# An attention and expert layer on eight cores: accumulators copied first and divided later, one turn for 512 rows, other spacing of the filler groups, normed rows written by ScalarE

## The chip, the cores and the metric

The kernel runs on the eight cores of one Trainium2 chip. Each core computes one of the eight sequences alone; they share the chip's memory. The metric is the time of one execution in microseconds on the slowest core. A core has TensorE (matmuls, with a weight load ahead of each), VectorE, ScalarE, GpSimd and SyncE, which work side by side, each in its own order, and are held together by semaphores. DMA queues are fed by SyncE, ScalarE and GpSimd. TensorE writes into PSUM, eight banks of 2 KB for each of 128 partitions; the other engines read it from there ("evict" it).

## The reference

One layer over x of shape (8, 4096, 1024), in float32. `layernorm` here has no weights.

```python
x = x + attn(layernorm(x))      # 16 heads of 64
x = x + ffn(layernorm(x))       # 8 experts, the best one for each row

# attn: q, k, v = x@Wq, x@Wkv; s = q*0.125 @ k^T
# p = exp(s - max) where j <= i, else 0
# out = (p @ v) / (sum(p) + 1e-8); out @ Wo + bo
# ffn: probs = softmax(x@Wr + br); e = argmax(probs)
# out = (relu(x@W1[e] + b1[e]) @ W2[e] + b2[e]) * probs[e]
```

## The kernel before

**Attention.** The work runs over eight head pairs f (two heads at once) and for each over 16 chunks c of 256 query rows. The scores of a chunk are computed in units of two key blocks: chunk c has c + 1 units, so a head pair has 136 units, in all 1088. Two units make a slot; there are 544 of them, 68 in each head pair. In slot s TensorE computes the scores of units 2s+2 and 2s+3 (`qk`, L604), while ScalarE takes the exponential of units 2s and 2s+1 (L754) and TensorE multiplies the probabilities of units 2s-2 and 2s-1 by the values (`pv`, L623). A column of ones beside the values gives the row sums. The scores have two buffers, and three in head pairs 1 to 6; the probabilities have six.

All accumulators of a chunk lie in one PSUM bank. After the last unit of a chunk VectorE runs `normalize` (L803 to L816): it copies the accumulators to SBUF (L809), which frees the bank for the next chunk (`v_acc`), adds the small constant (L811), takes the reciprocal (L812) and multiplies (L815), all at once and in this order. The mask on the diagonal is a VectorE instruction too (L800).

**Filler groups.** Everything else of TensorE is cut in groups and put between the units: X (transposes of a normed 128-row tile), K, Q (8 matmuls of 512 columns) and V (32 of 128) for 512 rows of a head pair, A (turn of the attention output of a chunk, 2 transposes, L668), W (half an output projection of a tile, L676), T (transposes of the second normed tile, L683), R (router) and D (dispatch ranks). Each group writes one PSUM bank and VectorE evicts it (L824 to L869). In head pairs 1 to 6 there is one filler bank (7), as the third score buffer takes the others; in the first and last there are three. In program order VectorE evicts the groups that end in a slot, in the place at which TensorE runs them.

The order is worked out by a planner, `Plan.schedule` (L68 to L221). It holds a queue of groups with deadlines in slots and walks through the slots with its own estimates: ScalarE's time for two units, TensorE's base of a slot, and a budget of filler (0.69 in head pairs 1 to 6) with a carry of up to 0.45. In each slot it takes the first group that is ready by its estimate (`ready`) and whose bank is free (`find_bank`, `bank_t`). A group whose deadline has come is taken whatever the bank, and whole:

```python
bank_t[b] = now + (.75 if pair else 0.0) + spent + (.35 if g.kind == "A" else 1.0)   # L202
if dl <= slot or any(q[0] <= slot for q in queue[:40]):                              # L189
    n = left
```

A turn's deadline is three slots after its chunk's last unit (L91).

**Layer norms.** VectorE takes statistics of a tile (`stats`, L784 to L787); GpSimd makes `rstd` (a power) and `nmr`, and then writes the normed row itself (`norm`, L522 to L526), for tiles 8 to 31 of the first norm and for all 32 of the second. The first eight tiles of the first norm are written by ScalarE (L745). The second norm's row and the gate (the reciprocal of the softmax sum, written by `gate` beside the row, L885) are stored together in `r_hbm` by SyncE (`store_xn2`, L488 to L491), twelve tiles behind the loads; eight places hold normed rows. GpSimd also adds the output bias to x (L572) in the last head pair.

**End of the first stage.** When the last W group is evicted, ScalarE issues twelve loads of 1 MB of expert weights (L773, L775; three more at L768). VectorE's `dispatch` makes the token table `tidx` (L920). SyncE waits until all rows have landed; then the experts' stage gathers rows by `tidx` (L1005). That stage is not in the diff.

## Time and profile before

| | us |
|---|---|
| median of 3 runs | 2213.67 (2203.48 to 2214.2) |
| the profiled execution, its time | 2217.7 |
| its span, core 1 (the slowest) | 2216.1 |
| spans of the eight cores | 2132.4 to 2216.1 |

| core 1, from : to | us | TensorE busy | ScalarE busy |
|---|---|---|---|
| first head pair 45.2 : 273.4 | 228.2 | 179.9 | 133.1 |
| head pairs 1 to 6 273.4 : 1192.7 | 919.3 | 780.9 | 750.7 |
| last head pair 1192.7 : 1461.5 | 268.8 | 228.9 | 129.3 |
| to the last W 1461.5 : 1487.1 | 25.6 | 19.5 | 0.2 |
| to the end of the stage 1487.1 : 1546.0 | 58.9 | 7.6 | 0.2 |
| experts 1546.0 : 2216.1 | 670.1 | 595.5 | 178.5 |

The head pairs are cut at the start of their first exponential. "Busy" is the time in which an engine worked; "idle before" a group of instructions is the time in which its engine stood still just ahead of them, with what ended it behind an arrow. PE is TensorE, DVE is VectorE, ACT is ScalarE, POOL is GpSimd, SP is SyncE; a small q is the part of an engine that issues DMAs. L668 is line 668 of the kernel before. PEclk is the share of TensorE's full clock that was granted.

### The profile page before, as it was taken

How to read it: one execution, taken by the hardware profiler on the slowest of the kernel's cores; microseconds unless marked ns; L12 is line 12 of the kernel's file. 1: busy time of each engine (PE TensorE's matmuls, PEld its weight loads, DVE VectorE, ACT ScalarE, POOL GpSimd, SP SyncE). 2: the span in 40 equal slices, each digit the busy share in tenths (PEclk: the TensorE clock that was granted, in tenths of full speed). 3: DMA queues.
4: the chain of work that ended last, by engine and by line, in shares of the span. 5: the costliest groups of instructions: out<-in, count | busy, mean ns of one | idle time of the engine just before them, and what ended most of it. 6: DMA issues, size and time to landing. Idle time of an engine off the chain costs nothing. (4 is left out here: it accounts for less than half of the span.)

```text
span 2216.1 us, 61094 instructions; the slowest of 8 cores (2132.4 to 2216.1 us)
## 1 busy us (share of the span) xinstructions
PE 1821.5 (82%) x24056; PEld 1195.4 (54%) x24056; DVE 751.4 (34%) x1729; ACT 1198.0 (54%) x1730; POOL 553.0 (25%) x636
## 2 busy tenths in 40 slices
PE   2679978888888789788898788861897988999998
PEld 1445545555555455455555444431665665776665
DVE  3664232232332332323323676772121211221211
ACT  2248878878789689788796444420222222322232
POOL 2340000000000000000000445532443443444442
PEclk8689999999999999999998899995898998999999
DMA  7212046446466365475451445569257293573620
GB/s 184 90 62 36 10 74 92 78 65 97 76 88 89 62 100 81 71 96 78 71 85 26 137 139 171 159 217 282 83 228 237 73 337 128 207 259 110 230 81 25
DMA packets 83875, 266.77 MB, mean 120 GB/s; under 512 B 32657, under 2 KB 32785, under 8 KB 77970
## 3 DMA queue, kind: packets, MB, share of 16 engines
q0 software_dynamic: 60992, 185.54, 37.7%
q1 hardware_dynamic: 20306, 60.56, 8.5%
q10 hardware_dynamic: 2304, 16.78, 2.7%
q8 instruction: 203, 3.33, 0.6%
q14 instruction: 70, 0.57, 0.1%
HBM read 581.78 MB, written 112.74 MB: 313 GB/s over the span
## 5 line engine op out<-in xcount | busy, mean ns | idle before, releaser
L754 ACT ACTIVATE arena<-PS 128x1024 bf16<-128x1024 f32 (+1 forms) x1088 | 1007.1, 1005 | 417.7 <-PE PS L604 413.0
L1117 ACT ACTIVATE arena<-PS,arena 128x128 bf16<-128x128 f32 x624 | 177.3, 370 | 462.1 <-PE PS L1090 376.4
L623 PE MATMUL PS<-arena 128*128 128x65 bf16 x8448 | 380.9, 197 | 53.0 <-DVE acc_sb L809 43.2
L623 PEld LDWEIGHTS PS<-arena 128*128 128x128 bf16 x8448 | 311.2, 99 | 188.3 <-issue 181.3
L604 PE MATMUL PS<-arena 64*128 64x256 bf16 (+1 forms) x4352 | 353.8, 277 | 24.3 <-ACT arena L754 12.6
L1090 PE MATMUL PS<-arena 128*128 128x128 bf16 x4992 | 307.4, 222 | 34.0 <-issue 28.2
L1090 PEld LDWEIGHTS PS<-arena 128*128 128x128 bf16 x4992 | 290.3, 99 | 57.0 <-issue 46.4
L652 PE MATMUL PS<-arena 128*128 128x512 bf16 x1024 | 284.8, 399 | 33.2 <-DVE arena L831 16.8
L1104 PE MATMUL PS<-arena 128*128 128x512 bf16 x1248 | 280.9, 384 | 0.0
L535 POOL DMA_DIRECT2D w_bf<-w_l x128 | 66.1, 517 | 839.8 <-ACT arena L754 839.8
L604 PEld LDWEIGHTS PS<-arena 64*128 64x128 bf16 x4352 | 164.8, 96 | 176.3 <-issue 135.4
L1016 POOL DMA_INDIRECT arena<-w_bf,widx x156 | 156.0, 1000 | 305.1 <-PE PS L1104 170.3
L1104 PEld LDWEIGHTS PS<-arena 128*128 128x128 bf16 x1248 | 121.8, 99 | 142.0 <-issue 6.9
L652 PEld LDWEIGHTS PS<-arena 128*128 128x128 bf16 x1024 | 86.9, 101 | 110.5 <-issue 59.3
L661 PE MATMUL PS<-arena 128*128 128x128 bf16 x2048 | 143.4, 221 | 1.8 <-DVE arena L829 0.9
L676 PE MATMUL PS<-arena 128*128 128x512 bf16 x512 | 133.5, 402 | 13.0 <-DVE arena L843 6.6
L1142 DVE SCALAR_TENSOR_TENSOR arena<-PS,arena 128x512 f32<-128x512 f32 x78 | 55.0, 747 | 257.8 <-PE PS L1104 251.5
L661 PEld LDWEIGHTS PS<-arena 128*128 128x128 bf16 x2048 | 119.8, 99 | 5.9 <-issue 5.1
L1124 DVE COPY arena<-PS 128x1024 bf16<-128x1024 bf16 x39 | 27.0, 692 | 276.0 <-PE PS L1074 268.9
L809 DVE COPY acc_sb<-PS 128x260 f32<-128x260 f32 x128 | 54.8, 428 | 140.9 <-PE PS L623 140.0
L668 PE MATMUL PS<-ident_s,arena 128*128 128x128 bf16 x256 | 36.4, 225 | 73.4 <-DVE arena L831 29.0
L829 DVE CAST arena<-PS 128x512 bf16<-128x512 f32 x64 | 44.2, 691 | 154.4 <-PE PS L652 148.8
(108 smaller groups left out, 1179.0 us busy)
## 6 DMA issues: line engine op xcount, KB each, us to landing
w_bf<-w_l POOLq DMA_DIRECT2D x128, 512.0 KB, 6.0
arena<-x_in SPq DMA_DIRECT2D x64, 512.0 KB, 5.0
r_hbm<-arena SPq DMA_DIRECT2D x32, 512.0 KB, 4.1
arena<-w_bf ACTq DMA_DIRECT2D x16, 1024.0 KB, 23.7
r_hbm<-arena SPq DMA_DIRECT2D x32, 256.5 KB, 6.5
arena<-wqkv_l POOLq DMA_DIRECT2D x8, 768.0 KB, 10.0
arena<-w_bf,widx POOLq DMA_INDIRECT x156
arena<-wo POOLq DMA_DIRECT2D x1, 1280.0 KB, 11.3
```

What stands on the lines that cost most here:

```text
L535: G.dma_start(w_tab(j)[e, j % 2, :, half * 2048:half * 2048 + 2048], src[e, j % 2, :, half * 2048:half * 2048 + 2048]).then_inc(d_cv[k % 4 ...
L604: mm = T.matmul(S_ps[:, plan.sbuf[u], h, at:at + w], k_f[n.f % 2][hp, kb * 128:kb * 128 + 128], q_f[hp, n.c * 256 + q0:n.c * 256 + q0 + w] ...
L623: mm = T.matmul(PV_ps[:, h, q0 // 128 + qb, :], p_sb[:, u % 6, h, at + qb * 128:at + qb * 128 + 128], v_f[n.f % 2][:, kb, h, :], start=sta ...
L652: mm = T.matmul(out, w_f[g.f % 2][:, w0 + dc * 128:w0 + dc * 128 + 128], xnT[:, g.c * 4096 + dc * 512:g.c * 4096 + dc * 512 + 512], start= ...
L661: mm = T.matmul(out[:, t * 128:t * 128 + 128], xnT[:, o:o + 128], w_f[g.f % 2][:, 2048 + dc * 128:2048 + dc * 128 + 128], start=dc == 0, s ...
L676: mm = T.matmul(out, attnT[:, o:o + 128], wo_at(fc)[:, g.half * 512:g.half * 512 + 512], start=fc == 0, stop=fc == 7)
L754: A.activation(p_sb[:, u % 6, :, 0:w], S_ps[:, plan.sbuf[u], :, 0:w], AF.Exp, scale=DH ** -0.5).then_inc(a_exp, 1)
L1016: G.indirect_dma_start(pair[b][j], None, w_rows(j), IndirectOffsetOnAxis(widx[:, tile_of(s):tile_of(s) + 1], 0), element_offset=j % 2 * 12 ...
L1090: mm = T.matmul(PS[:, o:o + 128], slot[b][j][:, dc * 512 + i * 128:dc * 512 + i * 128 + 128], xT[s % 2][:, dc * 128:dc * 128 + 128], start ...
L1104: mm = T.matmul(PS[:, 2048 + half * 512:2560 + half * 512], h_sb[:, hc, :], slot[b][4 + hc // 4][:, o:o + 512], start=hc == 0, stop=hc == 15)
L1117: re = A.activation(h_sb[:, hc, :], PS[:, hc * 128:hc * 128 + 128], AF.Relu, bias=bias[b][:, hc:hc + 1])
L1142: V.scalar_tensor_tensor(out_sb[s % 2][:, sl], PS[:, 2048 + half * 512:2560 + half * 512], gate_row(s), x2_row(s)[:, sl], ALU.mult, ALU.ad ...
```

## The change

- `normalize` becomes `keep_sums` (the copy) and `divide` (the rest). The copy stays where it was. The division waits in `pending`: it runs in the next slot, after that slot's evictions, or ahead of the next copy.
- A turn (A) takes two chunks, 512 rows, with four transposes; in the last head pair it remains one chunk, two transposes. `attn_tm` holds four chunks instead of two.
- In the planner a turn is ready 3.2 after its chunk (1.8 before) and due eight slots after it (three before). A bank is taken as free 1.2 after a group (1.0) and 0.7 after a turn (0.35). The budget in head pairs 1 to 6 is 0.8 (0.69). T is ready 6.0 after W (9.0).
- GpSimd makes the scales alone; ScalarE writes all normed rows, behind its exponentials of a slot that the planner gives: the slot before the transposes for the first norm, two slots after the tile's last W for the second.
- A normed row is stored four tiles behind the loads, without its gate. The gates are kept in `gate_sb` and stored by themselves, 512 values of 4 bytes for each 512 rows, the last three groups of them at the end of SyncE's order.
- Some small tiles move into the arena.

```diff
-            steps, cost = {... "A": (2, .056),
+            steps, cost = {... "A": (2 if f == 7 else 4, .056),
...
-            for c in range(NC):
-
-                r = NC * f + c + 2
+            for c in range(NG):
+
+                r = NC * f + 2 * c + 4
                 after = last[r // NC, r % NC] // 2 if r < 8 * NC else nu
-                add(min(last[f, c] // 2 + 3, after), "A", f, c)
+                for half in range(2 if f == 7 else 1):
+                    add(min(last[f, 2 * c + 1] // 2 + 8, after), "A", f, c, 0, half)
...
-                budget = (.95, .69, .69, .69, .69, .69, .69, 2.05)[f] + carry
+                budget = (.95, .8, .8, .8, .8, .8, .8, 2.05)[f] + carry
...
-                    bank_t[b] = now + (.75 if pair else 0.0) + spent + (.35 if g.kind == "A" else 1.0)
+                    bank_t[b] = now + (.75 if pair else 0.0) + spent + (.7 if g.kind == "A" else 1.2)
...
+            def store_gates(c):
+                S.wait_ge(v_gate, c + 1)
+                S.dma_start(r_hbm[c * 512:(c + 1) * 512, 1536:1537].rearrange("(t p) o -> p t o", p=128),
+                            gate_sb[:, 4 * c:4 * c + 4].unsqueeze(2),
+                            allow_slow_non_contiguous=True).then_inc(d_gate, 16)
...
-                if i >= 12:
-                    store_xn2(i - 12)
+                if i >= 4:
+                    store_xn2(i - 4)
+                if i >= 12 and i % 4 == 0:
+                    store_gates(i // 4 - 3)
...
+            def norm_row(i):
+                k = i % 8
+                A.wait_ge(g_rs2, i + 1)
+                if i >= 8:
+                    A.wait_ge(p_grp, ev("T", 7, (i - 8) // 4, i % 4))
+                    A.wait_ge(d_xn2[k], 16 * (i // 8))
+                A.activation(xn2(i), x2(i), AF.Identity, bias=nmr[:, k:k + 1], scale=rstd[:, k:k + 1]).then_inc(a_xn2, 1)
+
+            at_slot = defaultdict(list)
+            for s in range(plan.n_slots):
+                for i in plan.s1[s]:
+                    at_slot[max(s, plan.begin["X", 0, i // 4, i % 4, 0] - 1)].append((norm_tile, i))
+            for i in range(NT):
+                at_slot[plan.done["W", 7, i // 4, i % 4, 1] + 2].append((norm_row, i))
...
+                        if pending:
+                            divide(pending.pop())
...
                     if u is not None and units[u].last:
-                        normalize(units[u])
+                        if pending:
+                            divide(pending.pop())
+                        keep_sums(units[u])
+                        pending.append(units[u])
```

## Rows read from the trace of the kernel before

**Rows 1.** The page: each engine's busy time, share of the span, instructions.

```profile
PE 1821.5 (82%) x24056; PEld 1195.4 (54%) x24056; DVE 751.4 (34%) x1729; ACT 1198.0 (54%) x1730; POOL 553.0 (25%) x636
```

**Rows 2.** Stretches: length, each engine's busy time (instructions), PEclk, DMA share, GB/s.

```profile
45.20:273.40 228.20, 179.92 (x2398) 115.17 (x2394) 114.49 (x267) 133.06 (x141) 53.02 (x82) 0.86 0.19 52
273.40:1192.70 919.30, 780.92 (x12120) 498.24 (x12121) 275.97 (x721) 750.65 (x818) 69.61 (x134) 0.96 0.54 80
1192.70:1461.50 268.80, 228.93 (x2669) 130.84 (x2670) 182.34 (x434) 129.28 (x143) 122.36 (x108) 0.93 0.46 140
...
1487.10:1546.00 58.90, 7.63 (x104) 6.41 (x104) 18.51 (x74) 0.23 (x1) 8.00 (x12) 0.53 0.96 277
```

**Rows 3.** TensorE's waits from 273.4 to 1192.7: total us, times, longest.

```profile
PE PS L668 <- DVE arena L831: 27.7, 23, 1.7
PE PS L668 <- DVE arena L827: 25.6, 24, 1.2
...
PE PS L668 <- DVE arena L829: 12.7, 12, 1.1
```

**Rows 4.** Groups of instructions from 273.4 to 1192.7: busy, mean ns, idle before.

```profile
L754 ACT ACTIVATE arena<-PS 128x1024 bf16<-128x1024 f32 (+1 forms) x818 | 752.4, 1007 | 168.6 <-PE PS L604 165.0
L623 PE MATMUL PS<-arena 128*128 128x65 bf16 x6339 | 284.3, 196 | 25.9 <-DVE acc_sb L809 17.1 <-issue 6.8 <-ACT arena L754 1.5
L604 PE MATMUL PS<-arena 64*128 64x256 bf16 x3268 | 262.3, 275 | 15.4 <-ACT arena L754 9.1 <-issue 6.1
...
L652 PE MATMUL PS<-arena 128*128 128x512 bf16 x768 | 214.1, 394 | 26.2 <-DVE arena L831 16.8 <-DVE arena L834 8.1 <-DVE arena L827 1.2
```

**Rows 5.** Instructions in order of time: one projection group's end and the turn.

```profile
748.10 0.69 DVE L827 CAST arena<-PS 128x512 bf16<-128x512 f32 x1 [1.11 <-PE PS L652]
749.05 0.27 PE L668 MATMUL PS<-ident_s,arena 128*128 128x128 bf16 x2 [1.05 <-DVE arena L827]
```

**Rows 6.** The two engines that write normed rows, whole span, as in rows 4.

```profile
L526 POOL TENSOR_SCALAR arena<-arena,rstd,nmr 128x1024 bf16<-128x1024 f32 x56 | 66.6, 1189 | 10.0 <-POOL nmr L524 9.6 <-DVE veps L787 0.4
...
L745 ACT ACTIVATE arena<-arena,nmr,rstd 128x1024 bf16<-128x1024 f32 x8 | 9.7, 1238 | 4.9 <-POOL nmr L548 4.9
```

**Rows 7.** The last head pair: waits of TensorE, and single instructions.

```profile
PE PS L623 <- DVE acc_sb L809: 13.2, 6, 5.3
PE PS L676 <- DVE arena L843: 6.3, 2, 4.4
...
1233.48 9.43 POOL L572 TENSOR_TENSOR arena<-arena 128x1024 f32<-128x1024 f32 x4 [70.24 <-DMA arena<-x_in]
1236.53 1.88 DVE L800 TENSOR_TENSOR arena<-arena,tri_s 128x512 bf16<-128x512 bf16 x1
```

**Rows 8.** The stage's end in order of time.

```profile
1487.16 2.62 ACTq L773 DMA_DIRECT2D arena<-w_bf  x4
1487.63 37.07 SPq L491 DMA_DIRECT2D r_hbm<-arena  x12
1489.82 10.80 ACTq L775 DMA_DIRECT2D arena<-w_bf  x8
1499.59 0.55 POOL L523 TENSOR_TENSOR rstd<-veps,mhalf 128x1 f32<-128x1 f32 x1 [21.83 <-DMA r_hbm<-arena]
1505.26 0.55 POOL L523 TENSOR_TENSOR rstd<-veps,mhalf 128x1 f32<-128x1 f32 x1 [3.32 <-DMA r_hbm<-arena]
...
1516.52 0.69 PE L683 MATMUL PS<-ident_s,arena 128*128 128x128 bf16 x5 [3.25 <-POOL arena L526]
1535.36 0.18 DVE L920 TENSOR_SCALAR tidx<-arena 128x39 int32<-128x39 f32 x1
1547.09 1.11 POOL L1005 DMA_INDIRECT arena<-r_hbm,tidx  x1 [30.72 <-issue]
```

**Rows 9.** DMA queues from 1487 to 1546: packets, MB, share of 16 engines.

```profile
q10 hardware_dynamic: 1728, 12.58, 79.1%
q1 hardware_dynamic: 1872, 3.68, 16.3%
```

More of the change, by code:

```diff
@@ L7 @@
 from contextlib import ExitStack
-from collections import namedtuple
+from collections import defaultdict, namedtuple
 F32 = mybir.dt.float32
@@ L182, in schedule @@
                     self.index[pick[2][:5]] = len(self.groups)
+                    self.begin[pick[2][:5]] = slot
                     self.bank_prev.append(bank_g.get(b))
@@ L329, in stage_att @@
         wo_lo = at(192.25, 10)
-        attn_tm = at(202.25, 1).rearrange("p (b t h d) -> p b t h d", b=2, t=2, h=2)
+        attn_tm = at(202.25, 2).rearrange("p (t h d) -> p t h d", t=8, h=2)
         zero_sb = at(192.25, 8)
@@ L520, in gpsimd_prog, with scales @@
             G.dma_start(w_f[1], wqkv_l[1]).then_inc(d_w[1], 16)
-            def norm(k, src, dst, done):
+            def scales(k, done):
                 g_then(G, G.tensor_tensor(rstd[:, k:k + 1], veps[:, k:k + 1], mhalf[:], ALU.pow))
-                g_then(G, G.tensor_scalar(nmr[:, k:k + 1], mv[:, k, 0:1], rstd[:, k:k + 1], -1.0,
-                                          ALU.mult, ALU.mult))
-                G.tensor_scalar(dst, src, rstd[:, k:k + 1], nmr[:, k:k + 1], ALU.mult, ALU.add).then_inc(done, 1)
+                G.tensor_scalar(nmr[:, k:k + 1], mv[:, k, 0:1], rstd[:, k:k + 1], -1.0,
+                                ALU.mult, ALU.mult).then_inc(done, 1)
             def convert(k):
@@ L541, in gpsimd_prog @@
                 if i >= 8:
-                    G.wait_ge(p_grp, ev("X", 0, (i - 8) // 4, i % 4))
-                k = i % 8
-                if i >= 8:
-                    norm(k, x1(i), xn1(i), g_xn)
-                else:
-                    g_then(G, G.tensor_tensor(rstd[:, k:k + 1], veps[:, k:k + 1], mhalf[:], ALU.pow))
-                    G.tensor_scalar(nmr[:, k:k + 1], mv[:, k, 0:1], rstd[:, k:k + 1], -1.0,
-                                    ALU.mult, ALU.mult).then_inc(g_rs, 1)
+                    normed(G, i - 8)
+                scales(i % 8, g_rs)
             G.wait_ge(d_z, 16)
@@ L577, in gpsimd_prog @@
                 G.wait_ge(v_s2, i + 1)
-                if i >= 4:
-                    G.wait_ge(p_grp, ev("T", 7, (i - 4) // 4, i % 4))
-                    if i >= 8:
-                        G.wait_ge(d_xn2[i % 8], 16 * (i // 8))
-                norm(i % 8, x2(i), xn2(i), g_xn2)
+                if i >= 8:
+                    G.wait_ge(a_xn2, i - 7)
+                scales(i % 8, g_rs2)
                 if i + 4 < NT:
@@ L680, in filler @@
                     if lo == 0:
-                        T.wait_ge(g_xn2, tile + 1)
+                        T.wait_ge(a_xn2, tile + 1)
                     for dc in range(lo, hi):
@@ L775, in scalar_prog @@
                         A.dma_start(slot_b[j], w_piece(j, 4)).then_inc(d_pre[1, j], 16)
+                for norm, i in at_slot[s]:
+                    norm(i)
                 for c in range(NG):
@@ L840, in evict @@
                         V.wait_ge(d_x2[g.t], 16 * g.c)
-                        V.wait_ge(g_xn2, tile - 3)
+                        V.wait_ge(a_xn2, tile - 3)
                     sl = slice(g.half * 512, g.half * 512 + 512)
@@ L883, in gate @@
                 then_chain(V, V.tensor_reduce(den_sb[:], pe_sb[:], AX.X, ALU.add))
-                for t in range(4):
-                    r = V.reciprocal(xn2g(4 * c + t)[:, 1024:1026].bitcast(F32), den_sb[:, t:t + 1])
-                r.then_inc(v_gate, 1)
+                V.reciprocal(gate_sb[:, 4 * c:4 * c + 4], den_sb[:]).then_inc(v_gate, 1)
             def dispatch():
```

102 lines of the change are left out of this document (56 added, 46 removed).

## The prediction

> **What bounds the kernel now.** I read the page's first lines, then the stretches of the program, then TensorE's waits in each stretch, then single places in order of time. Of the span of 2216.1 us TensorE is busy for 1821.5 and ScalarE for 1198.0 [rows 1]. Five stretches matter [rows 2]. In the first head pair (45 to 273 us) TensorE is busy 179.9 of 228.2. In the six middle head pairs (273 to 1193) it is busy 780.9 of 919.3, ScalarE 750.7. In the last head pair (1193 to 1461) it is busy 228.9 of 268.8. From 1487.1 to 1546.0 it does 7.6 us of work in 58.9, while the DMA engines are at 0.96. The experts' stage, 670.1 us, is not in the diff.
>
> In the middle stretch TensorE idles 138.4 us, and its waits add up to most of that: 66.0 us (59 waits) of a turn of the attention output (L668) behind the eviction of a projection group [rows 3], 26.1 us of a projection group (L652) behind an eviction, 17.1 us on the accumulator copy, 9.1 us on ScalarE, some 13 us of "issue" [rows 4]. ScalarE's 168.6 us of idle time is nearly all a wait for TensorE's scores (165.0) [rows 4]. So TensorE sets the pace there, and each of its waits counts. One place shows the commonest: a K group has ended, its cast starts at 748.10, takes 0.69, and the turn starts at 749.05 after 1.05 us of idle TensorE [rows 5]. There is one filler bank in this stretch, and the turn was put in the slot in which the projection group before it ended, as its deadline (three slots after the chunk) left no choice.
>
> **Middle head pairs.** The change turns two chunks at once (48 groups in place of 96), gives them a deadline eight slots after the later chunk, and lets the planner reuse a bank 1.2 us after a projection group (1.0 before) and 0.7 after a turn (0.35). A turn, or a projection group behind an eviction, is then started only when the bank should be free. What goes is 66.0 + 26.1 = 92.1 us. The turns' matmuls stay (192, on each side). I leave 5 us of these waits, as each group still meets its bank and a Vector instruction can be in the way.
>
> What comes late next is ScalarE. A slot is two units. Their exps are 1.007 each [rows 4], 2.01 a slot in full slots. TensorE's part is 8 score matmuls at 262.3/3268 = 0.080 and 16 value matmuls at 284.3/6339 = 0.045, 1.36 together [rows 4], beside the filler. The work is constant, but it is spread less evenly: by the diff's numbers (0.8 a slot plus up to 0.45 carried) a K or Q group begins with up to six matmuls where 0.69 gave five, and when a group ends late in a slot the next slot stays empty. A matmul of these is 214.1/768 = 0.279 [rows 4]. Six give 1.36 + 1.67 = 3.03 us, against 2.01 of exps. The extra matmul costs at most 96 x 0.28 = 27 us, and an empty slot at most 2.01 - 1.36 = 0.65, once for each of 48 K/Q/V trios, 31 us. Both are paid only where the third score buffer (one unit ahead, 1.0 us) doesn't even them out. The rows are nearer to "evened out": in 919 us TensorE waited for ScalarE's buffers only 9.1 us [rows 4]. With 87 us gone TensorE's 832 us stand against ScalarE's 751, so it remains the slower of the two on the whole. I take 17 of the 58. Net: 92 - 5 - 17 = **70 us less**; ends 31 (all 58 paid, and three more) and 100 (nothing paid, and 8 us from the clock, which is 0.96 here, 1.00 being full [rows 2]).
>
> **Accumulator copy ahead, division later.** The copy that frees the accumulator already stood ahead of the division. What moves are the add, the reciprocal and the product, which now stand behind the next slot's evictions. The 17.1 us of waits [rows 4] are the copy itself and a handoff, and stay. An eviction in the same slot comes about 1.2 us earlier; it was seldom what TensorE waited for. Counted in the 92. The division delays nothing: turns wait 3.2 us by plan, attn_tm has four places.
>
> **First head pair.** 24 tiles that GpSimd normed (1.19 each) are normed by ScalarE, 1.24 each by its first eight tiles [rows 6], 30 us in all. ScalarE has 95 us idle there [rows 2]; the place is after the exps of the slot before the transpose. GpSimd's path shortens by as much as ScalarE's grows. I take 0; ends -6 and +12 (half a microsecond held for each tile).
>
> **Last head pair.** TensorE is idle 39.9 us [rows 2]: 13.2 for the copy, 6.3 for an eviction ahead of W groups, the rest in small waits [rows 7]. The worst copy (5.3 us) is late because a W eviction waited for GpSimd's bias adds (9.43 for four) and a mask took 1.88 us beside them [rows 7]; those bias adds stay. GpSimd loses 32 norms of 1.19, and so as many collisions. Against that, ScalarE's norm stands in order before the next exps, two slots after the tile's W. That slot is 268.8/68 = 3.95 us long; statistics and scales need some 5 us from the W (an estimate: an eviction, two statistics and two scales with handoffs, each at about GpSimd's 0.55 [rows 8] or a row's 1.19 [rows 6]), so a short hold is likely, on an engine idle for half of this stretch. On SyncE's queue a row's store now stands before the load of the next x tile, and waits for the norm; the load has four tiles of lead, which covers it. If it did not, W groups would wait some 5 us each. Net **-3**; ends -12 and +15.
>
> **The tail.** After the last W the store of normed rows 20 to 27 stands behind the gates and in a full DMA queue; GpSimd waits 21.83 us for a row's place, then 3.32, then twice about 2 (two of the four such rows stand), and the last transposes start at 1516.5 [rows 8]. From there it is 19.0 us to the token table (1535.5). The stage ends when the last stores land: SyncE's last is issued by 1524.7, and the gather starts at 1547.1 [rows 8]. Between, twelve 1 MB weight pieces fill the engines: 79.1% of 16 engines for 59 us on ScalarE's queue, 16.3% on SyncE's [rows 9].
>
> With the change rows are stored when normed, without a gate, so the places are free. The last row's norm stands behind ScalarE's issue of the twelve pieces, which ends 13.4 us after the last W (1487.2 to 1500.6) [rows 8]. Last transpose: 13.4 + 1.24 + 0.2 = 14.8 after the last W, where it was 29.4. Token table at 33.8 in place of 48.3. The end of the stage gains less. The twelve pieces still need 0.791 x 59 = 46.7 us of the engines. The gates are now stores of 512 four-byte elements, 32 for each engine, and three of them are issued last. If each takes a turn with one of the weights' 12 x 128 packets (0.791 x 59 x 16 / 1536 = 0.49 us), 96 turns last until the weights are through: end at 46.7 + 3 or so, 50 in place of 58.9, 9 us less. If they pass quickly, the token table decides: 34, 25 less. If each small element costs as much as SyncE's packets do, 0.163 x 59 x 16 / 1872 = 0.08 us, 8 us come back and nothing is gained. I take **-10**; ends -25 and 0.
>
> The Trainium skill, "DMA: Bandwidth & Descriptors", section "Queues, rings and completion order", says that an engine changes between queues at packet boundaries, a packet being several descriptors. The landings (GpSimd starts a row 5.7 us after the one before [rows 8], about the 46.7 / 12 = 3.9 us of a weight piece and a store) agree with either; by that rule, with a gate store's 32 elements in a packet or two, the result is the quick end. The same page's "Specifications" says that transfers under 512 B are a read-modify-write; by it the slow end, 0, would be the case. No row here shows a 4-byte store.
>
> **Sum.** On the profiled run, 2217.7 us (span 2216.1), 4.0 above the median of 2213.67: -70 + 0 - 3 - 10 = -83. From the median: **2131**.
>
> **Rivals.**
> - The stalls go but lumps starve ScalarE, all 58 us, and the tail gives nothing: -31 - 3 = -34, about 2180. For it: slots of 3.03 against 2.01. Against it: 9.1 us of buffer waits. Chance 0.16.
> - The tail comes early as well (quick gates, by the page's rule): -70 - 3 - 25 = -98, 2116, inside the forecast's own range; a chance of 0.2 within it. With the full 100 in the middle it goes below 2095: 0.06.
> - The plan doesn't space them: empty slots put it behind its deadlines, and whole groups are forced into one slot on a busy bank as before. Then 92 stays and 10 is gained: 2204, or nothing. For it: by hand a trio takes seven slots and its turn one, of the 68/8 = 8.5 there are, which is tight; against it: it fits. Chance 0.08.
> - **The other side:** ScalarE is in order, so 56 norms (24 and 32) hold the exps behind statistics, scales and the twelve issues. Last head pair and first have two score buffers, so a held exp holds TensorE. Price: if the mean hold that reaches TensorE is 1.5 us, 56 x 1.5 = 84 takes the gain; at 2.5 us the time is 2270. For it: 5 us of chain against 3.95 of slot. Against it: about half of ScalarE idle in both stretches. Chance 0.1.
>
> Forecast 0.6, own range 2105 to 2165. A difference under 0.5% (11 us) is what a measurement here can't tell from none. Faster: 0.6 + 0.16 + 0.06 = 0.82; same 0.08; slower 0.1. The range for 8 in 10 runs from 2095 to 2188.
>
> **What would show it.** In the middle stretch, L668's waits behind evictions fall from 66 to under 8 us, and the stretch from 919 to about 849, with "L604 <- ACT" rising from 9 to perhaps 25. If that stretch is over 885, the lumps are the cause, if TensorE's waits for VectorE stay, the spacing. ScalarE's wait on L754's scores near the norms, or TensorE's wait on the exps in the first and last head pair over 30 us, would show the other side. In the tail the last transpose should come 15 us after the last W and the gather about 50. It is wrong if the middle stretch keeps its length.

## The result: 2100.48 us, and where it came from

The changed kernel takes 2100.48 us (median of four runs, 2082.83 to 2111.21); the kernel before, on the same chip, 2213.5. The ratio is 0.9492, 95% interval 0.9421 to 0.9563. Forecast were 2131 with a range from 2095 to 2188: the direction and the range hold, but the time lies 31 us under the forecast and 5 under the likeliest case's own range. Some executions of any of these kernels are some per cent longer, with a lower granted clock on the cores of one die, so every median below is of the other executions (how many stands beside it), and the experts' means of e4 and e9 are left out, as their profiled executions were of that kind. The profiled run took 2111.2, its span is 2109.7, and its slowest core is again core 1. The page of the kernel after, first engine by engine:

```profile
PE 1796.0 (85%) x24056; PEld 1182.9 (56%) x24056; DVE 723.1 (34%) x1649; ACT 1257.2 (60%) x1786; POOL 486.8 (23%) x580
```

TensorE executes the 24056 matmuls of [rows 1] in 25.5 us less; ScalarE has the 56 norms more that GpSimd has less. The stretches, cut at the same events as [rows 2] (first exponential, first of the middle pairs, first of the last pair, last exponential, last W, gather, end; rows 2 cut at 1546.0, 1.1 us ahead of the gather at 1547.1 [rows 8], and the differences below go by the gather):

```profile
42.30:261.40 219.10, 178.38 (x2398) 114.16 (x2396) 111.09 (x258) 159.56 (x164) 25.22 (x59) 0.89 0.20 55
261.40:1090.80 829.40, 759.84 (x12103) 489.29 (x12100) 263.14 (x673) 748.74 (x816) 69.60 (x134) 0.99 0.62 89
1090.80:1357.90 267.10, 227.77 (x2682) 130.71 (x2683) 172.39 (x423) 157.54 (x169) 91.81 (x82) 0.95 0.48 146
1357.90:1384.70 26.80, 19.67 (x188) 10.98 (x185) 20.45 (x60) 6.32 (x6) 8.70 (x12) 1.00 0.86 278
1384.70:1430.30 45.60, 5.61 (x88) 4.87 (x88) 16.11 (x58) 1.47 (x2) 0.86 (x3) 0.50 0.92 295
1430.30:2109.70 679.40, 594.16 (x6552) 427.20 (x6552) 128.55 (x156) 177.38 (x625) 280.80 (x273) 0.96 0.48 165
```

On core 1 the first exponential comes 2.9 us sooner, then -9.1, **-89.9**, -1.7, +1.2 (to the last W), -14.4 (to the gather) and +10.4 in the experts' stage: -106.4 of one execution against the other. The middle stretch decides. TensorE's waits there:

```profile
PE PS L623 <- DVE acc_sb L831: 27.6, 46, 1.2
PE PS L604 <- ACT arena L774: 13.9, 59, 0.4
PE PS L623 <- issue: 10.4, 7, 3.8
PE PS L661 <- issue: 6.7, 3, 4.9
...
PE PS L669 <- DVE arena L858: 1.1, 1, 1.1
PE PS L652 <- DVE arena L863: 1.0, 5, 0.2
```

L669 is the turn (L668 before), and L854 to L863 are the evictions. Of the 92.1 us that turns and projections waited for evictions [rows 3, 4], 1.1 + 1.0 = 2.1 are left. The stretch fell by 89.9 for another reason than that these two numbers agree, though. TensorE's idle time fell from 138.4 to 829.40 - 759.84 = 69.6, by 68.8, since the wait for the accumulator copy rose from 17.1 to 27.6, ScalarE's from 9.1 to 13.9, and "issue" from some 13 to 23.4. The other 21.1 us are busy time: as many matmuls took 780.92 before and 759.84 after, at a mean granted clock of 0.96 and 0.99. In the records of this stretch the clock stands at one of its two levels, 2.4 or 1.2 GHz, so a mean under 1 is a share of time at 1.2. On core 1 it fell to 1.2 GHz eleven times in the middle of the kernel before, for 71.7 us in all, and five times, for 23.9, in the kernel after. Half of the 47.8 us between them, times TensorE's busy share of 0.85, is an estimate of 20 us, close to the 21.1. All sixteen falls began during a wait of TensorE of 0.85 us or more, or shortly behind one (3.1 us at most). Such times, taken with those 3.1 us, make up 41% of the stretch before (91 waits) and 14% after (27), so this is hardly chance, but it is a coincidence in time and not an experiment. The groups say it per matmul:

```profile
L774 ACT ACTIVATE arena<-PS 128x1024 bf16<-128x1024 f32 (+1 forms) x816 | 748.9, 1009 | 81.2 <-PE PS L604 77.3 <-issue 0.2
L623 PE MATMUL PS<-arena 128*128 128x65 bf16 x6339 | 280.2, 195 | 38.2 <-DVE acc_sb L831 27.6 <-issue 10.4
L652 PE MATMUL PS<-arena 128*128 128x512 bf16 x768 | 202.6, 387 | 1.5 <-DVE arena L863 1.0 <-issue 0.5
```

The 768 projection matmuls alone went from 214.1 us to 202.6 [rows 4]. ScalarE's wait for scores, 165.0 before, is 77.3: it is now busy 748.74 of 829.40, and the two engines are nearly even.

The tail, in order of time:

```profile
1387.09 9.97 ACTq L795 DMA_DIRECT2D arena<-w_bf  x8
1387.97 0.27 POOL L533 TENSOR_SCALAR nmr<-mv,rstd 128x1 f32<-128x1 f32 x1 [0.17 <-POOL rstd L532]
1397.27 1.24 ACT L757 ACTIVATE arena<-arena,nmr,rstd 128x1024 bf16<-128x1024 f32 x1 [14.49 <-issue]
1398.65 1.01 PE L684 MATMUL PS<-ident_s,arena 128*128 128x128 bf16 x8 [12.12 <-ACT arena L757]
1398.99 5.66 SPq L496 DMA_DIRECT2D r_hbm<-arena  x3
1417.54 0.18 DVE L946 TENSOR_SCALAR tidx<-arena 128x39 int32<-128x39 f32 x1
1430.26 1.10 POOL L1038 DMA_INDIRECT arena<-r_hbm,tidx  x1 [42.02 <-issue]
```

GpSimd no longer waits for a row's place (21.83 us in [rows 8]); the last norm has its scales at 1388.2 and stands behind ScalarE's issue of the weights until 1397.3. The last W ends at 1384.7, so the last transpose comes 14.0 us after it, the token table 33.0, the gather 45.6. SyncE issues the three gate stores last (L496), and the last of them lands at 1428.3, 0.4 us after the last weight piece (1427.9).

### The profile page after: what moved, and what is told of

Same layout as the page of the kernel before. It is cut to its first block and busy times, and to the rows that moved or that the text cites. A ratio compares the mean times of both kernels' runs of the same rounds, so it can differ in the third digit from the quotient of the medians.

```text
span 2109.7 us, 60873 instructions; the slowest of 8 cores (2053.9 to 2109.7 us)
## 1 busy us (share of the span) xinstructions
PE 1796.0 (85%) x24056; PEld 1182.9 (56%) x24056; DVE 723.1 (34%) x1649; ACT 1257.2 (60%) x1786; POOL 486.8 (23%) x580
## 5 line engine op out<-in xcount | busy, mean ns | idle before, releaser
L623 PE MATMUL PS<-arena 128*128 128x65 bf16 x8448 | 376.2, 196 | 56.2 <-DVE acc_sb L831 45.1
L604 PE MATMUL PS<-arena 64*128 64x256 bf16 (+1 forms) x4352 | 358.1, 272 | 49.2 <-ACT arena L774 37.4
L604 PEld LDWEIGHTS PS<-arena 64*128 64x128 bf16 x4352 | 160.2, 95 | 225.2 <-issue 193.6
L652 PE MATMUL PS<-arena 128*128 128x512 bf16 x1024 | 273.9, 394 | 5.6 <-DVE arena L851 4.1
L1137 PE MATMUL PS<-arena 128*128 128x512 bf16 x1248 | 278.1, 381 | 0.0
L661 PE MATMUL PS<-arena 128*128 128x128 bf16 x2048 | 137.7, 221 | 6.7 <-issue 6.7
L677 PE MATMUL PS<-arena 128*128 128x512 bf16 x512 | 128.0, 390 | 16.4 <-DVE arena L871 8.3
L652 PEld LDWEIGHTS PS<-arena 128*128 128x128 bf16 x1024 | 86.8, 101 | 81.3 <-issue 23.1
L661 PEld LDWEIGHTS PS<-arena 128*128 128x128 bf16 x2048 | 118.5, 99 | 13.1 <-issue 11.4
L574 POOL TENSOR_TENSOR arena<-arena 128x1024 f32<-128x1024 f32 x32 | 75.5, 2362 | 124.3 <-DMA arena<-x_in 124.3
```

Of the source, the lines that this page charges most:

```text
L574: G.tensor_tensor(x7(i), x7(i), bo_sb, ALU.add).then_inc(g_xb, 1)
L604: mm = T.matmul(S_ps[:, plan.sbuf[u], h, at:at + w], k_f[n.f % 2][hp, kb * 128:kb * 128 + 128], q_f[hp, n.c * 256 + q0:n.c * 256 + q0 + w] ...
L623: mm = T.matmul(PV_ps[:, h, q0 // 128 + qb, :], p_sb[:, u % 6, h, at + qb * 128:at + qb * 128 + 128], v_f[n.f % 2][:, kb, h, :], start=sta ...
L652: mm = T.matmul(out, w_f[g.f % 2][:, w0 + dc * 128:w0 + dc * 128 + 128], xnT[:, g.c * 4096 + dc * 512:g.c * 4096 + dc * 512 + 512], start= ...
L661: mm = T.matmul(out[:, t * 128:t * 128 + 128], xnT[:, o:o + 128], w_f[g.f % 2][:, 2048 + dc * 128:2048 + dc * 128 + 128], start=dc == 0, s ...
L677: mm = T.matmul(out, attnT[:, o:o + 128], wo_at(fc)[:, g.half * 512:g.half * 512 + 512], start=fc == 0, stop=fc == 7)
```

## The experiments

The theory: a turn's deadline three slots after its chunk forced it into the slot in which a projection group had just ended, and the late deadline is what removes the waits. The rivals: the larger spacing numbers do it; halving the number of turns does it; the early copy and late division do it. For the tail: gate stores that take turns with the weights, against a tail bound by the weights themselves.

The stages of all kernels, as means of the eight cores of each profiled execution, in us ("to last W" adds the first three columns behind the first head pair):

| kernel | first pair | middle | last pair | last exp to W | to last W | W to gather | experts | median (runs) |
|---|---|---|---|---|---|---|---|---|
| before | 227.3 | 916.5 | 270.2 | 25.0 | 1211.7 | 58.8 | 637.4 | 2213.5 (4) |
| e4_norms_only | 232.2 | 915.6 | 271.4 | 23.4 | 1210.4 | 48.2 | - | 2214.3 (8) |
| e1_spacing_only | 222.2 | 893.1 | 270.4 | 18.7 | 1182.2 | 49.1 | 642.0 | 2168.0 (1) |
| e9_deadline_only | 218.9 | 858.3 | 263.2 | 45.4 | 1166.9 | 54.6 | - | 2154.5 (3) |
| e12_small_at_once | 223.5 | 866.1 | 257.4 | 48.0 | 1171.5 | 46.5 | 644.1 | 2155.9 (3) |
| e7_late_small_turns | 218.4 | 820.0 | 256.2 | 48.7 | 1124.9 | 48.0 | 637.5 | 2113.3 (4) |
| e3_divide_at_once | 220.7 | 836.3 | 264.8 | 27.4 | 1128.5 | 49.8 | 637.4 | 2121.4 (2) |
| change (after) | 218.4 | 825.1 | 263.1 | 27.3 | 1115.5 | 49.3 | 650.0 | 2100.5 (4) |
| change, again (e10) | 218.4 | 820.5 | 264.5 | 28.3 | 1113.3 | 48.4 | 639.2 | 2093.4 (4) |
| e2_old_spacing | 218.2 | 820.4 | 265.7 | 21.6 | 1107.7 | 48.4 | 642.1 | 2102.1 (3) |
| e5_gates_early | 218.4 | 817.9 | 263.6 | 26.8 | 1108.3 | 44.6 | 639.5 | 2116.7 (4) |
| e6_norm_first | 218.2 | 816.1 | 262.1 | 27.8 | 1106.0 | 38.9 | 646.2 | 2089.7 (3) |
| e8_best | 218.5 | 816.0 | 262.6 | 21.6 | 1100.2 | 36.1 | 649.5 | 2088.1 (5) |
| e8 again (e11) | 218.3 | 816.5 | 263.4 | 21.8 | 1101.7 | 35.9 | 650.1 | 2082.8 (5) |

The experts' stage has the same code everywhere, and its mean moved from 639.2 to 650.0 between two executions of the change itself. So the medians of the whole kernel carry some 10 us that no part of the change explains; the stages are the sharper measure. How sharp, the table shows as well: four kernels have the change's order up to the last W (change, e10, e5, e6) and need 1106.0 to 1115.5 us for it, mean 1110.8; three have e2's (e2, e8, e11) and need 1100.2 to 1107.7, mean 1103.2. Two or three comparable runs stand behind e2, e3 and e12, too few to rank them by the median alone.

Three things weren't run: the late division under the old deadline, the 512-row turn with the old spacing and the division at once, and the 512-row turn with the old deadline.

**e4_norms_only.** The kernel before, with ScalarE's norms and the gates stored by themselves:

```diff
-            def norm(k, src, dst, done):          # GpSimd
+            def norm_row(i):                       # ScalarE, two slots behind the tile's last W
...
-                T.wait_ge(g_xn2, tile + 1)
+                T.wait_ge(a_xn2, tile + 1)
```

> The kernel before with the norm part alone: ScalarE writes the normed rows, rows stored without the gate, gates stored as 4-byte elements, T ready 6.0 after W. Turns, spacing and division as before. Theory (the norm part gives the first head pair's gain and the tail's): first head pair 228 to about 220 us, middle stretch unchanged at 919, the stretch from the last W to the gather 60 to about 46, in all about 2190. Rival (the first head pair's gain comes from the planner, and the tail's from TensorE being earlier): first head pair stays at 228, total 2200 to 2213. Second rival: GpSimd and VectorE collide less, and the last head pair gains 10 or more, total under 2185.

Measured: 2214.27 us (eight runs), ratio 1.0012 (0.9969 to 1.0054). The tail loses 10.6 us, the first head pair grows by 4.9, which neither theory had, the middle stays. So the tail's gain belongs to this part, and the first head pair's gain doesn't. TensorE's waits in the first head pair of this kernel show the price of the norms there:

```profile
PE PS L644 <- ACT arena L747: 14.0, 8, 3.7
```

Transposes of normed tiles (L644; L645 before) wait 14.0 us for ScalarE; the kernel before has 5.7 for ScalarE and 4.3 for GpSimd at that place.

**e1_spacing_only.** e4 with the two planner numbers of the change, turns and deadline as before:

```diff
-                budget = (.95, .69, .69, .69, .69, .69, .69, 2.05)[f] + carry
+                budget = (.95, .8, .8, .8, .8, .8, .8, 2.05)[f] + carry
...
-                ... + (.35 if g.kind == "A" else 1.0)
+                ... + (.7 if g.kind == "A" else 1.2)
```

> The norm part, and of the planner's changes only the bank spacing (0.7 and 1.2) and the budget of 0.8; turns stay at 256 rows with a deadline three slots after the chunk. Theory (what made TensorE wait was the forced turn, so that the spacing alone does little): by the planner's own lists 47 groups still start behind another in one slot and bank (55 before), so about 50 of the 92 us of waits stay, while the lumps (55 empty slots) come: middle stretch 919 to about 885. Rival (the spacing does it): middle stretch about 830, as in the changed kernel.

Measured: 2167.98 us (one run, so no ratio); its slowest core spans 2166.4. The middle falls by only 22.5 against e4. TensorE's waits in it (core 1; L667 is the turn):

```profile
PE PS L667 <- DVE arena L851: 17.5, 16, 1.4
PE PS L667 <- DVE arena L847: 17.4, 16, 1.4
PE PS L667 <- DVE arena L849: 16.3, 15, 1.4
```

51.2 us of turns behind evictions are still there. So a turn that its deadline forces is still forced under the new spacing.

**e2_old_spacing.** The other way round: the change, with the old spacing and budget.

> The changed kernel with the spacing of before (0.35 and 1.0) and the budget of 0.69; turns of 512 rows and their late deadlines stay. By the planner's lists 3 groups start behind another in one slot and bank, and no slot is empty. Theory (larger, later turns do it): the middle stretch stays at 829 plus or minus 12, and TensorE's waits behind evictions are under 30 us. Rival (the spacing does it): the waits of groups that start in the slot after (26 us in the kernel before) grow, the middle stretch is 870 or more, total 2140 or more. A third view (lumps cost 16 to 58 us, as the prediction had it): without empty slots it is faster than the changed kernel, middle stretch under 815.

Measured: 2102.13 us (three runs), ratio 0.9506 (0.9429 to 0.9582), as the change. The middle is 4.7 us shorter, which is within what the change's own order varies by (816.1 to 825.1). The last W comes 5.7 us sooner after the last exponential, and that isn't (21.6 to 21.8 with this order, 26.8 to 28.3 with the change's): in the order that the kernel writes out, 32 of the 512 W matmuls stand behind the last slot, where the change has 59. So with late turns and the late division the new spacing and budget give nothing; they cost 7.6 us to the last W, by the means above. TensorE's waits in its middle stretch:

```profile
PE PS L623 <- issue: 13.0, 9, 3.7
PE PS L623 <- DVE acc_sb L831: 12.7, 27, 1.7
...
PE PS L604 <- ACT arena L774: 2.0, 7, 0.3
```

With the smaller budget the copy costs 12.7 in place of 27.6 and ScalarE 2.0 in place of 13.9, and the other executions of both orders repeat it within 3 us. So the lumps are there. Most of it doesn't show in the length of the middle: the waits behind evictions are back at some 10 us, and this order does 80 more matmuls of the last pair's projections there (64 V, 8 K, 8 Q).

**e9_deadline_only.** One number of the kernel before:

```diff
-                add(min(last[f, c] // 2 + 3, after), "A", f, c)
+                add(min(last[f, c] // 2 + 8, after), "A", f, c)
```

> The kernel before with one number changed: a turn's deadline is eight slots behind its chunk in place of three (still not later than its place in attn_tm allows). Everything else is as before: turns of 256 rows, division at once, old spacing and budget, GpSimd's norms, gates with the rows. In the written order this leaves 8 groups begun behind another one on the same bank in one slot, where there were 55. Theory (the forced deadline made the waits): the middle stretch falls from 919 to 830 to 850 us (the rest of the change's gain there is the deferred division, 11 us), the first head pair loses up to 10 us too, the last pair and the tail stay as before (about 60 us from the last W to the gather), in all 2125 to 2145. Rival (the number of turns, or the four places of attn_tm, matter too): the middle stretch stays over 870, about 2170.

Measured: 2154.47 us (three runs), ratio 0.9699 (0.963 to 0.9769). The number alone gives 58 us in the middle and 8.4 in the first head pair, and so is one of the two large parts. But the expectation was missed by 9 us or more. The middle is at 858.3, and the last W comes 45.4 us after the last exponential in place of 25.0. In the order that the kernel writes out, work of the last pair has slipped: 40 and 41 K and Q matmuls (24 and 24 before) and 192 V matmuls (99) now stand in the last pair's slots, and 103 W matmuls behind the last slot (56). The true gain to the last W is 45. What keeps the middle long, on core 3:

```profile
PE PS L623 <- DVE acc_sb L809: 19.4, 38, 0.9
PE PS L652 <- DVE arena L834: 10.3, 8, 1.6
...
PE PS L668 <- DVE arena L831: 6.9, 7, 1.9
PE PS L668 <- DVE arena L827: 5.5, 4, 1.7
```

The turns' waits behind evictions are fewer than in [rows 3] (7 for 23, 4 for 24), but each is as long, 1.0 to 1.4 us where an eviction takes 0.69. Another, of L652, is 10.3 us for 8.

**e7_late_small_turns** and **e12_small_at_once.** e7 is e2 with 256-row turns in all pairs and the late deadline; e12 is e7 with the division right behind the copy.

```diff
-                for half in range(2 if f == 7 else 1):
+                for half in range(2):
...
 # e12 alone:
-                        if pending:
-                            divide(pending.pop())
                         keep_sums(units[u])
-                        pending.append(units[u])
+                        divide(units[u])
```

> The kernel with the old spacing and budget (the last one that kept the whole gain), but a turn again for each chunk of 256 rows, 96 groups of two transposes; only their deadline is the late one, eight slots behind the later chunk of a pair. Theory: what made the 92 us of waits was the deadline of three slots, which left the plan no other slot than the one in which a projection group had just ended. Then the late deadline alone does it: the middle stretch stays at 820 to 835 us, TensorE's waits in turns behind evictions under 10 us, and the kernel takes about 2110. Rival: half as many handovers of the one bank is what did it. Then 48 of 96 waits come back, about half of the 66 us and some clock with it: a middle stretch of 860 to 880, about 2150.

> The late deadline with turns of 256 rows as before, but the division again right behind the accumulator copy. From the first middle exponential to the last W the kernel before takes 1212 us (mean of cores), the deadline alone 1167, and the late small turns with the division deferred and four places in attn_tm 1125. 42 us lie between the last two, and at 512-row turns the deferral was worth 13. Theory A: evictions that wait behind the division cost more when there are twice as many turns; then this kernel takes 1155 to 1167 over that stretch and 2140 to 2150 in all. Theory B: the deferral is worth its 13 us here as well and the rest is the second pair of places and the norms; then 1135 to 1142 and 2120 to 2130.

Measured: e7 2113.29 us (four runs), ratio 0.9523 (0.946 to 0.9587); e12 2155.94 (three runs), ratio 0.9713 (0.9593 to 0.9834). e7 keeps the middle at 820.0, as its first theory said, yet part of that is the work that has slipped behind it as in e9: on core 1 TensorE is busy 746.16 us there, 14 less than in e2 (760.22). To the last W it needs 17 us more than e2: that is what halving the number of turns is worth. It isn't saved in the middle (820.0 and 820.4) but behind the last exponential (48.7 and 21.6), where e7 has 99 W matmuls left and e2 has 32; so it is what larger turns leave room for in the written order.

e12 is the surprise. 46.6 us to the last W come back when the division isn't deferred, slightly more than theory A's 42, and e12 (1171.5) stands where e9 does (1166.9). So the second pair of places in attn_tm, the norms, and the later `ready` and deadline of a pair's first turn together gave nothing there. The stretches of the middle, first e7, then e12, both on core 1 with the same 12002 matmuls:

```profile
258.50:1074.80 816.30, 746.16 (x12002) 482.77 (x12003) 264.32 (x714) 745.50 (x817) 69.59 (x134) 0.99 0.63 90
```

```profile
264.30:1122.50 858.20, 762.61 (x12002) 491.63 (x12003) 268.47 (x714) 747.47 (x817) 69.61 (x134) 0.97 0.59 86
```

TensorE's waits in e12 (L669 the turn, L652 and L661 projections, L604 scores):

```profile
PE PS L623 <- DVE acc_sb L831: 19.6, 33, 1.6
PE PS L669 <- DVE arena L863: 12.3, 9, 2.0
...
PE PS L652 <- DVE arena L854: 7.9, 6, 1.3
```

Of the 41.9 us between them, 16.5 are busy time at another clock and 25.4 are idle time. The add, reciprocal and product take 0.17 + 0.18 + 0.43 us and wait for one another; an eviction that should free TensorE's bank stands behind them. One place, where the add had started at 273.14:

```profile
273.77 0.43 DVE L841 TENSOR_TENSOR arena<-acc_sb,li_sb 128x256 bf16<-128x256 f32 x1 [0.17 <-DVE li_sb L837]
274.11 0.69 DVE L858 CAST arena<-PS 128x512 bf16<-128x512 f32 x1
275.06 0.27 PE L669 MATMUL PS<-ident_s,arena 128*128 128x128 bf16 x2 [1.95 <-DVE arena L858]
```

In the middle of e12, core 1, TensorE waits 50.2 us for evictions, 41 times, and 33 of these, 44.0 us, end with an eviction that ran right behind the division. In e7 none does.

**e3_divide_at_once.** The change, with the same edit as e12.

> The changed kernel with the division directly behind the copy. Theory (the copy stood first already, so deferring the rest gives next to nothing): total within 8 us of the changed kernel, TensorE's wait for the accumulator copy in the middle stretch about 28 us as there. Rival (the division in front of evictions and copies costs): 20 us or more slower, with waits of L652 and L669 behind evictions of over 10 us.

Measured: 2121.41 us (two runs), ratio 0.961 (0.9522 to 0.9698). The middle is 11.2 us longer, the first pair 2.3, the last 1.7. With the change's order the deferral is worth 13 us to the last W, or 18 against the mean of that order's four executions; the first theory is out, and the second expected 20 or more. On core 1 the waits behind evictions are back at 13 us, 10.0 of them of L652, at an unchanged clock of 0.99:

```profile
PE PS L652 <- DVE arena L863: 6.8, 5, 1.4
...
PE PS L652 <- DVE arena L858: 3.2, 16, 0.3
```

Why so much less than the 47 us between e12 and e7? Not because the division meets fewer evictions: on core 1 an eviction starts right behind a product 51 times in e12 and 49 times in e3. But in e3 TensorE then waits 28 times for 13.1 us, in e12 33 times for 44.0. e3 differs from e12 in the size of the turns and also in the spacing: in the written order 72 of its 192 filler groups of the middle begin two or more slots behind the group before on the bank, in e12 6 of 234. That fits the larger spacing as what makes the early division cheap; no run changes only one of the two, so it isn't shown.

**e5_gates_early** and **e6_norm_first.** e5 moves two of the last three gate stores ahead; e6 adds the last norm ahead of the weights' issue.

```diff
+            store_gates(5)
             for i in range(NT - 4, NT):
                 store_x2(i)
+                if i == NT - 1:
+                    store_gates(6)
                 store_xn2(i)
-            for c in range(5, NG):
-                store_gates(c)
+            store_gates(7)
...
 # e6 also: the block that issues the twelve weight pieces
-                if s == plan.done["W", 7, 7, 3, 1] + 1:
...
                 for norm, i in at_slot[s]:
                     norm(i)
+                if s == plan.done["W", 7, 7, 3, 1] + 2:
```

> The changed kernel, with the gates of rows 2560 to 3583 stored ahead, before the last four rows' stores; only the last 512 gates are stored at the very end. Theory: a 4-byte element of a gate store takes a turn of an engine with a packet of the weights, so three such stores set when the stage ends. With one in place of three behind the last row, up to 64 turns fewer of about 0.4 us: the gather starts 36 to 40 us after the last W, where it was 45.6. Rival: the stage ends with the weight pieces or with the token table (33 us after the last W) and its way to GpSimd, and the gates only fall in behind them: then it stays at 44 to 50.

> The kernel with the gates stored ahead, and in addition ScalarE norms the last row before it issues the twelve weight pieces. Theory: the last norm waited for nothing but that issue (14.5 us), so the last transpose comes 6 to 8 us after the last W in place of 14, the token table at about 26 in place of 33. If the gates, once early, leave the table as the last thing, the gather follows at 30 to 34. If the weights' own 40 to 47 us of transfer set the end, the gather stays at 44 to 50, since they now start a few us later.

Measured: e5 2116.68 us (four runs), ratio 0.9512 (0.9443 to 0.9581); e6 2089.66 (three runs), ratio 0.9411 (0.9347 to 0.9475). From the last W to the gather the means are 49.3 (change), 44.6 (e5), 38.9 (e6). e5 gains 4.7 and not the 6 to 10 of its theory. Part of the rest is that the last gates leave later: as a mean of the cores the last transpose comes 17.0 us after the last W (13.2 in the change), as ScalarE's issue of the last eight weight pieces, which stands ahead of the norm, took 8.6 to 14.8 us on them (7.8 to 10.3 in the change). It does separate the gates from the weights: on core 1 the gather starts at 1393.5, and the last weight piece lands at 1403.5. One gate store alone still takes long; first the change (three stores), then e5 (its last one): KB each, median us from issue to landing.

```profile
r_hbm<-arena SPq DMA_DIRECT2D x3, 2.0 KB, 24.0
```

```profile
r_hbm<-arena SPq DMA_DIRECT2D x1, 2.0 KB, 22.1
```

In e6 the last transpose comes 5.1 us after the last W, the table 30 after it (26 was expected), and the gather 37.7, on core 1, between the 30 to 34 and the 44 to 50 of its two theories:

```profile
1375.22 8.06 ACTq L798 DMA_DIRECT2D arena<-w_bf  x8
1383.38 0.23 ACT L802 ACTIVATE pe_sb<-sub_sb 128x32 f32<-128x32 f32 x1 [11.07 <-issue]
1383.71 0.19 DVE L912 TENSOR_REDUCE den_sb<-pe_sb 128x4 f32<-128x32 f32 x1 [6.08 <-ACT pe_sb L802]
1384.25 0.37 SPq L496 DMA_DIRECT2D r_hbm<-arena  x1
1397.08 0.18 DVE L947 TENSOR_SCALAR tidx<-arena 128x39 int32<-128x39 f32 x1
1405.03 1.10 POOL L1039 DMA_INDIRECT arena<-r_hbm,tidx  x1 [34.17 <-issue]
```

The norm no longer stands behind the weights' issue, but the router's exponential (L802) now does: it starts at 1383.38, and VectorE waits 6.08 us for it. That is the 4 us by which the table missed, and it delays the last gates as well. An order with that exponential ahead of the last eight pieces would be the next to try; it wasn't run. The last gate store is issued at 1384.25, lands at 1403.1, and the gather follows. So the gates end this stage in e6 too. The weights don't bound it: their last piece lands at 1423.6.

**e8_best**, and again as **e11_best_again** beside the change (**e10_change_again**) on one chip: e6 with the old spacing and budget.

> The changed kernel with the old spacing and budget, the gates stored ahead and the last norm ahead of the weights' issue. If the old spacing is worth the 5 us that its middle stretch showed, and the tail gains 6 to 12 us: about 2085 to 2095, a ratio of 0.942 to 0.948 with the kernel before. If neither holds: 2100, as the change.

> The changed kernel itself, beside the next one on the same chip, as a measure for it: a ratio of about 0.95.

> The changed kernel with the old spacing and budget, all gates but the last 512 stored ahead, and the last norm ahead of the weights' issue, beside the change on the same chip. By its stages (middle about 5 us shorter, last W 5 us after the last exponential's old place, gather 13 us earlier) it should be 10 to 20 us under the change; if the experts' stage gives that back by waiting for the same weights, 0 to 5.

Measured: e8 2088.06 us (five runs), ratio 0.9378 (0.9315 to 0.9441): the time as expected, the ratio somewhat lower. In the last comparison e10 took 2093.39 (four runs), ratio 0.9438 (0.9377 to 0.95), and e11 2082.76 (five), ratio 0.9371 (0.9312 to 0.943). The stages up to the gather are 24.2 us shorter in e11 than in e10 (0.1 + 4.0 + 1.1 + 6.5 + 12.5), the median 10.6, and the experts' mean is 10.9 longer. Both times the intervals touch those of the change, so it is a lead and no proof. Part of where it is given back can be seen on core 3, in the first 60 us after the gather's start, first e10, then e11:

```profile
1410.00:1470.00 60.00, 44.09 (x466) 34.02 (x467) 8.47 (x10) 13.03 (x43) 28.09 (x28) 0.78 0.34 92
```

```profile
1395.00:1455.00 60.00, 37.81 (x366) 27.91 (x367) 6.82 (x9) 10.33 (x33) 24.34 (x25) 0.73 0.43 141
```

The gather now runs while the weights still load (on this core their last piece lands 14.1 us after its start, in e10 2.4 us ahead of it; DMA 0.43 against 0.34), and TensorE does 366 matmuls where it did 466.

## Where the prediction was right, and where not

- **The bound and the mechanism** (TensorE sets the pace in the middle; 92.1 us of waits behind evictions go): right. 2.1 are left, where 5 were allowed.
- **Which edit does it.** The prediction put the removal down to 512-row turns, the late deadline and the bank times together. The runs separate them in one order of adding, to the last W: deadline 45 (e9 against before); deferral 47 at small turns and old spacing (e7 against e12); half as many turns 17 (e2 against e7); spacing and budget -8 (change against e2). In another order the shares differ: from e4 to e1 the spacing gives 28, and taken off last the deferral is 13 to 18 (e3).
- **17 us for lumps:** too much. The written order has 73 empty slots in the middle, more than the 48 that were priced, and yet the lumps cost 7.6 us to the last W (mean of four executions against mean of three); in the length of the middle they can't be told from its variation.
- **The clock, "at most 8", taken at 0:** the term that was mis-sized most. 21.1 us of busy time.
- **"The 17.1 us of waits are the copy itself, and stay":** they rose to 27.6. The lumps do this: with the old spacing and budget, at as few other waits, they are 12.7 (e2). The rise of ScalarE's wait to 13.9 was under the 25 allowed. In sum -70 was forecast for the middle and -89.9 measured; the end of 100 held.
- **Division "counted in the 92", since an eviction "was seldom what TensorE waited for":** the count was right (13.1 in e3 against 2.1, so 11 of the 92 come back), the reason wrong. In the kernel before, 35 of TensorE's waits in the middle, 35.6 us, end with an eviction that ran right behind the division (core 1). Of all the steps this is the one I understood least: with small turns the late deadline gives 40 to 45 us to the last W without the late division, and both together 87.
- **First head pair 0, ends -6 and +12:** failed, -9.1 on core 1 and -8.9 as a mean. I had weighed the norms alone. They cost 4.9 (e4), but the deadline rules the first pair too, and gives 8.4 by itself (e9).
- **Last head pair -3:** -1.7 on core 1, and +1.2 to the last W; means -7.1 and +2.3. The copy's wait fell from 13.2 to 4.4 us. ScalarE was held for scales, 26 times and 68.0 us in all from 1090.8 to 1384.7, and TensorE's wait for exponentials there was 15.2, under the 30 that would have shown **the other side**:

```profile
PE PS L604 <- ACT arena L774: 15.2, 23, 1.7
```

- **The tail -10:** -14.4. The last transpose 14.0 us after the last W (14.8 forecast), the table 33.0 (33.8), the gather 45.6 (50). The model, gate elements that take turns with weight packets until the weights are through, is what the landings show; the weights needed 43.2 us and not 46.7. Its two ends fell: not the table's 34, not the small elements' 0.
- **The rivals.** Lumps plus no tail (2180), plan doesn't space (2204) and the other side all fell. The 2116 of the early tail was near for another reason: its term for the tail, -25, wasn't there, and the middle and the first pair gave it.
- **The experts' stage,** taken as unchanged, was 10.4 longer on core 1. Two executions of the change differ by as much (650.0 and 639.2), so I assign it to nothing. What makes it vary stays open.

In the prediction the Trainium skill, "DMA: Bandwidth & Descriptors", section "Queues, rings and completion order", was set beside the gate stores: engines change queues at packet boundaries, a packet being several descriptors, which would have let 32 elements pass in one or two turns. The queue's rows between the first gate store's issue and the gather speak against that reading for these stores (packets, MB, share of 16 engines; q10 carries the weights, q1 the stores):

```profile
q10 hardware_dynamic: 1288, 9.33, 85.1%
q1 hardware_dynamic: 1728, 0.27, 5.1%
```

1728 packets for 0.27 MB: three stores of 512 elements are 1536 of them, so here a packet is one element. With that, the turns can be counted. From 1408 to 1426, with the weights under way:

```profile
q10 hardware_dynamic: 887, 6.46, 97.8%
q1 hardware_dynamic: 916, 0.00, 2.9%
```

916 elements beside 887 weight packets: one for one, 18 x 16 / 916 = 0.31 us for a turn of each engine. From 1426 to 1428.5, when 34 packets were left on the weights' queue, the other 634 passed at once. The elements' own share of engine time is small, so the stores wait rather than work. A store's 19 to 24 us are more than its 32 turns of that length. In the change it first stands behind the last row's store (256 KB, 9.5 us) in the same queue; in e6, where that store had landed at 1383.8, it still took 18.8 us, and the rest stays open.

## To carry over

Where several producers share one bank, look first at the deadline that a written order puts on the smallest of them: one number gave 45 us here. Keep what nobody waits for behind the evictions that free a bank, and try it together with the new order: the deferral was worth 13 to 18 us in one order and 47 in the other. And when stalls go, look for a second gain in the clock: here 69 us of idle time went, and 21 us of busy time with it.

## What the hardware showed that was not expected

- The same matmuls got faster when waits of about 1 us went. 780.92 us at a mean granted clock of 0.96, 759.84 at 0.99 (12120 and 12103 recorded); 762.61 at 0.97 and 746.16 at 0.99 for 12002 matmuls in e12 and e7. That is 21 and 16 us on top of the waits.
- A store of 512 values of 4 bytes takes 19 to 24 us from issue to landing while another queue moves 1 MB pieces at 84% of the engines, though it occupies them for hardly any time. Each 4-byte element took a turn with a packet of the weights, one for one (916 against 887), and the last 634 passed in 2.5 us when the weights were through. Three stores in a row needed 29.3 us and not three times as long (1399.0 to 1428.3).
- Late turns in a shared order can be paid elsewhere: with turns of 256 rows the last pair's projections slipped, and the last W came 20 us later after the last exponential though the middle stretch looked as good. A stretch alone can mislead; the sum to the next common event doesn't.
